# One strided tensor_reduce in place of six additions behind a per-head convolution

## What was changed

The rows of `z` become 8 channels wide, with no tail; the products of the fifth block of pairs are written by two instructions of 128x128 elements in place of one of 128x256; and one `tensor_reduce` over the eight rows writes `aT`. The two additions that GpSimd made in two heads go, and so does the clearing of `z`. `junk` gets a tile of its own.

```diff
-        z = sb("z", [P, LB, 8, HW], F32)
-        ze = sb("ze", [P, LB, 2, HC // 2], F32)
+        z = sb("z", [P, LB, 8 * HC], F32)
+        junk = sb("junk", [P, L], mybir.dt.bfloat16)
...
-            nc.gpsimd.memset(z[:, :, :, :], 0.0).then_inc(zeroed, 1)
...
-                V.tensor_tensor(over(z[:, 0, 0, 0:1], [ZS, LB], [HW, 3], [1, HC]),
+                V.tensor_tensor(over(z[:, 0, 0:1], [ZS, LB], [HC, 3], [1, HC]),
                                 over(psA[:, 0, HC:HC + 1], [512, LB], [HC, 3], [1, HC]),
                                 over(qd, [QS, LB], [B, 3], [1, HC]), ALU.mult)
-                V.tensor_tensor(over(z[:, 0, 3, 0:1], [ZS, LB], [HW + B, 4], [1, HC]),
+                V.tensor_tensor(over(z[:, 0, 3 * HC:3 * HC + 1], [ZS, LB], [HC + B, 4], [1, HC]),
                                 over(yv, [512, LB], [HC, 4], [1, HC]),
                                 over(q, [QS, LB], [0, 4], [1, HC]), ALU.mult)
-                V.tensor_tensor(over(z[:, 0, 7, HC // 2:HC], [ZS, LB], [HC // 2, 2], [1, HC // 2]),
-                                over(psA[:, 0, 4 * HC:4 * HC + 1], [512, LB], [0, 2], [1, HC // 2]),
-                                over(q, [QS, LB], [HC // 2, 2], [1, HC // 2]), ALU.mult).then_inc(conv_used, 1)
+                y4 = over(psA[:, 0, 4 * HC:4 * HC + 1], [512, LB], [B, HALF], [1, B])
+                V.tensor_tensor(over(z[:, 0, 7 * HC + HC // 2:7 * HC + HC // 2 + 1], [ZS, LB], [B, HALF], [1, B]),
+                                y4, over(q, [QS, LB], [B, HALF], [1, B]), ALU.mult)
+                V.tensor_tensor(over(z[:, 0, 4 * HC:4 * HC + 1], [ZS, LB], [HC + B, HALF], [1, B]),
+                                y4, over(qT[:, 0, s, HC // 2:HC // 2 + 1], [QS, LB], [B, HALF], [1, B]),
+                                ALU.mult).then_inc(conv_used, 1)
...
-                z8, tail = z[:, :, :, 0:HC], z[:, :, :, HC:HW]
-                link(V.tensor_tensor(z8[:, :, 0:4], z8[:, :, 0:4], z8[:, :, 4:8], ALU.add))
-                if not tail_on_pool:
-                    link(V.tensor_tensor(ze[:, :, :, :], tail[:, :, 4:6], tail[:, :, 6:8], ALU.add))
-                link(V.tensor_tensor(z8[:, :, 0:2], z8[:, :, 0:2], z8[:, :, 2:4], ALU.add))
-                if not tail_on_pool:
-                    link(V.tensor_tensor(ze[:, :, 0, :], ze[:, :, 0, :], ze[:, :, 1, :], ALU.add))
-                a = aT[:, :, s * HC:(s + 1) * HC]
-                link(V.tensor_tensor(a, z8[:, :, 0], z8[:, :, 1], ALU.add))
-                if tail_on_pool:
-                    dve.wait_ge(tail_summed, 2 * (n - HG + TAILS + 1))
-                V.tensor_tensor(a[:, :, 0:HC // 2], a[:, :, 0:HC // 2], ze[:, :, 0, :], ALU.add)\
-                    .then_inc(head_summed, 1)
+                V.tensor_reduce(aT[:, :, s * HC:(s + 1) * HC], z[:, :, :].rearrange("p l (t c) -> p l c t", t=8),
+                                AX.X, ALU.add).then_inc(head_summed, 1)
```

More of the change, by code:

```diff
@@ L124, in xattn_ffn @@
         xl = ct[:, 2:4, :].rearrange("p a l -> p (a l)").bitcast(F16).rearrange("p (t l) -> p t l", t=NT)
-        junk = ze[:, :, :, :].rearrange("p a b c -> p (a b c)").bitcast(mybir.dt.bfloat16)
         xf = qn
@@ L191, in xattn_ffn @@
         conv_used = sem("conv_used")
-        tail_summed = sem("tail_summed")
         head_summed = sem("head_summed")
@@ L218, in xattn_ffn @@
         BEFORE = 3
-        TAILS = 2
         EARLY = BEFORE + HG + 2
@@ L369, in low_products @@
                 nc.gpsimd.tensor_tensor(kv[:, par, 1, :], prod[:, :], kv[:, par, 0, :], ALU.subtract).then_inc(kv_lo, 1)
[L371 to L379, removed]
             pool.wait_ge(ctx_placed, 4)
@@ L394, in _ @@
                     head(s + 2, s + 2)
-                if s >= HG - TAILS:
-                    sum_tail(s)
                 low_weights(BEFORE + s - 1)
@@ L515, in terms @@
                 dve.wait_ge(conv_done, n + 1)
+                if not isinstance(n, int) or n:
+                    dve.wait_ge(head_summed, n)
                 if s == 0:
@@ L519, in terms @@
                 qd = qT[:, 0, s, B:B + 1]
-                QS, ZS = HG * HW, 8 * HW
-                V.tensor_tensor(over(z[:, 0, 0, 0:1], [ZS, LB], [HW, 3], [1, HC]),
+                QS, ZS, HALF = HG * HW, 8 * HC, CH // 2
+                V.tensor_tensor(over(z[:, 0, 0:1], [ZS, LB], [HC, 3], [1, HC]),
                                 over(psA[:, 0, HC:HC + 1], [512, LB], [HC, 3], [1, HC]),
                                 over(qd, [QS, LB], [B, 3], [1, HC]), ALU.mult)
-                V.tensor_tensor(over(z[:, 0, 3, 0:1], [ZS, LB], [HW + B, 4], [1, HC]),
+                V.tensor_tensor(over(z[:, 0, 3 * HC:3 * HC + 1], [ZS, LB], [HC + B, 4], [1, HC]),
@@ L527, in terms @@
                                 over(yv, [512, LB], [HC, 4], [1, HC]),
                                 over(q, [QS, LB], [0, 4], [1, HC]), ALU.mult)
-                V.tensor_tensor(over(z[:, 0, 7, HC // 2:HC], [ZS, LB], [HC // 2, 2], [1, HC // 2]),
-                                over(psA[:, 0, 4 * HC:4 * HC + 1], [512, LB], [0, 2], [1, HC // 2]),
-                                over(q, [QS, LB], [HC // 2, 2], [1, HC // 2]), ALU.mult).then_inc(conv_used, 1)
-            def sum_terms(n, s, tail_on_pool=False):
-                dve.wait_ge(conv_used, n + 1)
-                z8, tail = z[:, :, :, 0:HC], z[:, :, :, HC:HW]
-                link(V.tensor_tensor(z8[:, :, 0:4], z8[:, :, 0:4], z8[:, :, 4:8], ALU.add))
-                if not tail_on_pool:
-                    link(V.tensor_tensor(ze[:, :, :, :], tail[:, :, 4:6], tail[:, :, 6:8], ALU.add))
-                link(V.tensor_tensor(z8[:, :, 0:2], z8[:, :, 0:2], z8[:, :, 2:4], ALU.add))
-                if not tail_on_pool:
-                    link(V.tensor_tensor(ze[:, :, 0, :], ze[:, :, 0, :], ze[:, :, 1, :], ALU.add))
-                a = aT[:, :, s * HC:(s + 1) * HC]
-                link(V.tensor_tensor(a, z8[:, :, 0], z8[:, :, 1], ALU.add))
-                if tail_on_pool:
-                    dve.wait_ge(tail_summed, 2 * (n - HG + TAILS + 1))
-                V.tensor_tensor(a[:, :, 0:HC // 2], a[:, :, 0:HC // 2], ze[:, :, 0, :], ALU.add)\
-                    .then_inc(head_summed, 1)
@@ L551, in post, with sum_terms @@
+            def sum_terms(n, s):
+                dve.wait_ge(conv_used, n + 1)
+                V.tensor_reduce(aT[:, :, s * HC:(s + 1) * HC], z[:, :, :].rearrange("p l (t c) -> p l c t", t=8),
+                                AX.X, ALU.add).then_inc(head_summed, 1)
             def post(G, slot_x):
@@ L674, in _ @@
             split_low(1, 1)
-            dve.wait_ge(zeroed, 2)
             for s in range(HG):
@@ L680, in _ @@
                 unpack(BEFORE + s)
-                sum_terms(s, s, s >= HG - TAILS)
+                sum_terms(s, s)
             dve.wait_ge(down_in, 16)
@@ L1133, in _ @@
                 unit(last_group, t)
-LINKS = 107
+LINKS = 67
 _INS = ['x', 'ctx_2048', 'L0_xattn_ssm_kernel', 'L0_xattn_D', 'L0_ffn_gate_up_packed', 'L0_ffn_gate_up_scales',
```

## The computation

```
# _L0_xattn_ref, k = v = ctx, q = layernorm(x)
kv = jnp.einsum('bhil,bhjl->bijhl', k_, v_)
y = irfft(rfft(kv) * rfft(ssm_kernel))[..., :L]
out = y + kv * D
out = jnp.einsum('bijhl,bhil->bjhl', out, q_)

x = x + _L0_xattn_ref(ctx_2048, ctx_2048, _layernorm(x), ssm_kernel, D, 8)
x = x + _L0_ffn_ref(_layernorm(x), ...)     # silu(gate) * up, down, then y / rms
```

## The kernel as it stood

| | before |
|---|---|
| time, median of 3 runs | 671.04 us |
| profiled execution's own time (its span) | 670.8 us |
| TensorE busy | 541.7 us (81%) |
| VectorE busy | 536.5 us (80%) |
| ScalarE busy | 237.8 us (35%) |
| GpSimd busy | 204.2 us (30%) |
| chain that ended last | VectorE 45%, TensorE 31%, issue 10% |

### Its profile

The page is one execution under the profiler, slowest core; times in us unless marked ns, Lnnn a source line. Parts: engine busy times, 40 slices in busy tenths (PEclk is TensorE's granted clock), DMA queues, the critical chain, the costliest instruction groups (busy, mean ns, idle before and its releaser), DMA issues.

```text
span 670.8 us, 8830 instructions
## 1 busy us (share of the span) xinstructions
PE 541.7 (81%) x3130; PEld 306.2 (46%) x3130; DVE 536.5 (80%) x1041; ACT 237.8 (35%) x399; POOL 204.2 (30%) x122
## 2 busy tenths in 40 slices
PE   1464465455987789999899889998998899999995
PEld 1343244343554445554455545544554455444442
DVE  7699999999889998695899997858999978422232
ACT  2524644565643322135522121355221213422200
POOL 3473564453375875000333420003344200000000
PEclk9767777755988999999999999999999999999998
DMA  8200002002100100005111000052110000200001
GB/s 178 56 17 27 22 16 80 0 1 50 45 17 18 30 17 16 1 1 172 49 32 32 17 16 2 0 168 51 31 31 16 16 0 1 63 1 1 0 17 47
DMA packets 19504, 22.72 MB, mean 34 GB/s; under 512 B 4554, under 2 KB 13258, under 8 KB 19466
## 3 DMA queue, kind: packets, MB, share of 16 engines
q1 hardware_dynamic: 17162, 18.06, 10.3%
q10 hardware_dynamic: 2304, 4.20, 2.2%
HBM read 17.97 MB, written 4.28 MB: 33 GB/s over the span
## 4 chain that ended last, share of the span: by engine, by line
DVE 45%; PE 31%; issue 10%; ACT 5%; POOL 4%; DMA 2%; SPq 1%; ACTq 0%; DVEq 0%; POOLq 0%
PE psF L1045 15%; PE psF L1033 11%; DVE z L538 9%; DVE hT L627 6%; DVE z L526 5%; PE psA L990 4%; DVE z L541 3%; DVE z L522 3%; DVE ze L540 3%; DMA ct<-in_ctx_dram 2%; DVE hT L631 2%; DVE xlT L628 2%; DVE hT L644 2%; DVE aT L545 2%; DVE z L530 1%
## 5 line engine op out<-in xcount | busy, mean ns | idle before, releaser
L1033 PE MATMUL psF<-xlT,wgu 128*128 128x512 f16 x1056 | 236.0, 382 | 8.5 <-ACT wd L757 8.5
L990 PE MATMUL psA<-kv,toe 128*128 128x288 f16 x960 | 142.8, 313 | 66.8 <-POOL kv L369 29.3
L1033 PEld LDWEIGHTS psF<-xlT,wgu 128*128 128x128 f16 x1056 | 103.8, 99 | 130.5 <-issue 13.2
L990 PEld LDWEIGHTS psA<-kv,toe 128*128 128x128 f16 x960 | 99.5, 106 | 110.5 <-issue 53.1
L329 POOL TENSOR_TENSOR prod<-kT 128x1024 f32<-128x1024 f32 x32 | 79.5, 2484 | 227.8 <-ACT kT L757 116.3
L1045 PE MATMUL psF<-wd,hT 128*128 128x512 f16 x528 | 115.6, 379 | 0.0
L1045 PEld LDWEIGHTS psF<-wd,hT 128*128 128x128 f16 x528 | 51.5, 98 | 60.9
L757 ACT ACTIVATE hT<-sg 128x512 f16<-128x512 f32 x44 | 27.8, 632 | 133.4 <-DVE sg L638 133.4
L538 DVE TENSOR_TENSOR z<-z 128x1024 f32<-128x1024 f32 x32 | 69.4, 2170 | 0.3
L757 ACT ACTIVATE kv<-prod 128x1152 f16<-128x1152 f32 x32 | 37.2, 1161 | 87.2 <-POOL prod L332 87.2
L638 DVE SCALAR_TENSOR_TENSOR sg<-psF,cst,sg 128x512 f32<-128x512 f32 x44 | 32.8, 746 | 34.9 <-PE psF L1033 30.2
(11 more groups left out here) (121 smaller groups left out, 554.7 us busy)
## 6 DMA issues: line engine op xcount, KB each, us to landing
toe<-toe_scratch SPq DMA_DIRECT2D x32, 256.0 KB, 3.2
ct<-in_ctx_dram SPq DMA_DIRECT2D x16, 256.0 KB, 4.4
xt<-in_x_dram SPq DMA_DIRECT2D x16, 256.0 KB, 4.7
out_dram<-xt ACTq DMA_DIRECT2D x16, 256.0 KB, 2.9
xlT<-_ffn_gate_up_packed_dram SPq DMA_DIRECT2D x1, 704.0 KB, 9.4
packed_d<-n_L_ffn_down_packed_dram SPq DMA_DIRECT2D x1, 352.0 KB, 6.9
toe_scratch<-aT SPq DMA_DIRECT2D x1, 80.0 KB, 6.1
aT<-_L_xattn_ssm_kernel_dram SPq DMA_DIRECT2D x1, 64.0 KB, 1.9
```

What stands on the lines that cost most here:

```text
L990: last = T.matmul(psA[:, l, 0:NP_], toe[:, par, a, (l - m) * P:(l - m + 1) * P], kv[:, par, b, m * NP_:(m + 1) * NP_], start=(m == 0 and i ...
L1033: last = T.matmul(psF[:, 2 * par + which, :], wgu[:, a, k, c0:c0 + P], xlT[:, b, k, :], start=(k == 0 and i == 0), stop=(k == LB - 1 and i ...
```

## Forecast, written ahead of the run

The prediction took VectorE to bound the kernel while heads are convolved. Gains of 5 us (first group), 10 (second) and 18 (third and fourth) sum to 33, so 671 - 33 = 638 us, range 625 to 656 us.

## On the chip

Faster: a run takes 4.6% less time than it did.

The changed kernel takes 641.1 us, median of four runs (640.35 to 642.39), against 671.17 us for the kernel before, measured beside it. The ratio is 0.9535, with a 95% interval of 0.9502 to 0.9569. The profiled execution after took 640.6 us.

The account below looks back on a forecast made before the run.

Parts of the forecast that it names:

- VectorE bounds the heads, and the additions suffer from GpSimd: Head convolutions: VectorE busy 39.31 of 40 us in the third group; first addition 2.17 us on average against 1.2 with GpSimd quiet.
- GpSimd doesn't slow the reduce: Sum of eight rows in each head: the new reduce was assumed to take no longer because of GpSimd's work.
- The reduce at 2.29 us: Sum of eight rows in each head: the strided reduce of 2048 elements was taken to cost the contiguous row's 2.29 us.
- The relief of VectorE: VectorE's work in the heads: some 2.5 us less a head, some 80 us in all, most of it not cashable.
- The third and fourth group, 9 us each, until TensorE is the bound: Heads of these groups: TensorE idle 4.6 of 40 us, 1.2 us a head, bound near 9.2 us; 18 us in all.
- The second group, 10 us from TensorE's idle time: Heads of the second group: TensorE idle 11.4 of 80 us, of which 10 us were taken as gain.
- The first group, 5 us of gain: Heads of the first group: unslowed additions of about 3.3 us a head, so 0.8 us gained over six heads.
- The sum of 33 us: Whole kernel: the gains of all four groups together, nothing elsewhere, taking 671 us to 638 us.
- The rival: Reduce in all 32 heads: 256-byte stride makes it 6.9 us, 1.5 us more a head, near 715 us; slower given 0.05.

## Looking back

### Why the prediction was right, and where a part of it was not

**The main cause of the outcome (671.2 to 641.1 us)** is that VectorE's sum of eight rows (`z`, behind each head's convolution) was on the path in three of four groups and was lengthened there by GpSimd's products, which VectorE's additions had to wait out; the change makes it shorter and independent of GpSimd, until TensorE is the bound. In the third group a head took 10.47 us on VectorE before, and takes 8.85 us on TensorE after. Three measurements show the parts. With all additions and tails kept, but GpSimd's long product cut to a quarter in the third and fourth group, these two groups ran at 8.85 us a head too and the kernel took 655.4 us. With the layout without tails alone, and three additions in place of the reduce, it took 648.6 us. So of the 30 us the layout, which takes the tail additions and the final one away, is enough for about 23, and the reduce on top of it brings the rest; what the reduce would bring without the layout was not run. The two causes overlap, because TensorE's work ends the gain by either. What waiting for GpSimd costs shows with the layout kept: three additions that take 2.33 us by themselves gave 648.6 us, and a reduce that reads neighbouring values, takes 2.28 us and is not held up gave 636.0 us.

**VectorE bounds the heads, and the additions suffer from GpSimd: right for the second to fourth group.** In the third, the first addition took 3.26 us beside a GpSimd product of 2.62 us and 1.72 beside one of 1.08 us; both times it ended about 1.1 us behind GpSimd's instruction. The Trainium skill states this for VectorE instructions with two inputs in SBUF against GpSimd instructions that read SBUF (page "SBUF — State Buffer", section "Who interferes with whom": one fully blocks until the other is through), and the traces agree.

**"GpSimd doesn't slow the reduce": right.** It took 3.63 to 3.76 us in all 32 heads, with GpSimd busy or idle. The same section of the Trainium skill says that on this chip a `tensor_reduce` never contends, which these durations bear out.

**The reduce at 2.29 us: wrong in size; it took 3.73.** The contiguous row was taken for a strided one. With the eight values next to each other, or 8 bytes apart, the same reduce took 2.28 us, and at 16 bytes 3.85. The relief of VectorE was forecast at 2.5 us a head and 80 us in all. The additions took 153.4 us and the reduce takes 118.7; the split product costs 0.56 us in place of 0.42. That is about 0.94 us a head, and VectorE's busy time fell by 29.4 us. The 2.5 us rest on the average of 4.8 us of additions a head; they took 3.3 us in the first group, 5.7 to 7.9 us for six heads of the second, and 5.5 us for six of the third and of the fourth. The Trainium skill has a reason (page "SBUF — State Buffer", section "Door 1: The DMA port swizzle": lines of 16 bytes, where "each access that crosses to a new line pays a penalty"). The runs agree with lines of 16 bytes, but where that page of the Trainium skill counts a distance of four float32 values as free, it cost the full price here.

**The third and fourth group, 9 us each, until TensorE is the bound: right,** 8.5 each. The bound was put near 9.2 us a head, 1.2 us less than before, for all eight heads; it is 8.85 us, 1.6 us less, and only five of the eight steps from head to head were shortened by so much, so two errors of size nearly cancel. The step stood although the reduce is longer, since only 1.6 us a head could be taken before TensorE became the bound. That is in part luck: VectorE was just under the bound, and in the head shown in the timeline it idled 0.20 us. With a reduce 1.45 us shorter, its values next to each other, the period stayed at 8.85 us, so TensorE is the bound there.

**The second group, 10 us from TensorE's idle time: too small.** It gave 13.8 us. TensorE's idle time there fell from 11.5 to 0.4 us, where the prediction took 10 of 11.4. That leaves 2.7 us, in which TensorE counts as busy, so that idle time alone did not show them. Of these, 1.7 us are the clock in one pair of 24 matmuls of the feed-forward layer. Kernel before: the window (columns as in the windows above, the granted clock is the 0.83), then this pair and a later one:

```profile
200.00:210.00 10.00, 7.70 (x39) 3.98 (x38) 9.76 (x21) 4.13 (x6) 5.95 (x5) 0.83 0.09 26
...
205.22 7.03 PE L1033 MATMUL psF<-xlT,wgu 128*128 128x512 f16 x24 [2.30 <-ACT wd L757]
...
231.58 5.34 PE L1033 MATMUL psF<-xlT,wgu 128*128 128x512 f16 x24 [2.46 <-ACT wd L757]
```

The first of them took 7.03 us: within that window the clock was at its lower level, 1.2 GHz, from 206 to 209.5 us, behind a wait of 2.30 us. The same pair took 5.34 us after the change, with no wait before it and the clock granted in full. The wait alone doesn't explain the clock, since the later pair had one of 2.46 us before it and ran at the full clock; why the clock fell once is open. The last 1.0 us was not taken apart.

**The first group, 5 us of gain: wrong; it lost 1.8 us** (and 1.3 were won ahead of it). Two steps failed. One is the size of the reduce: six additions took 3.3 us there, uncontended, and the reduce takes 3.7, so on VectorE nothing was left to gain. The other is that VectorE, busy all the time there, is what sets the pace, so that every microsecond off it counts. The steady period (third to seventh head) was 12.42 us before, with six additions; 12.41 with the shorter layout and three, 2.3 us; 12.41 with the reduce of neighbouring values, 2.28 us; and 12.64 with the 3.7 us reduce. A load that changes by a microsecond without moving the period is not the bound. Only the first two heads followed it: from the first to the eighth head the group took 87.0 us before, 85.3 with three additions, 84.9 with the fast reduce and 88.8 with the slow one. The traces point to a ring from the unpacking of the weights over ScalarE's scaling and split to GpSimd's products and back to the unpacking, whose small instructions take 2.2 us in place of 0.27 while GpSimd works; only the periods are measured, the ring is read from the timeline. The slow reduce leaves one more of the unpacking instructions behind GpSimd's last, which is part of the 0.23 us a head that it lost; the rest is open.

The sum of 33 us thus came to 30 because errors cancel: about 4 us too little for the second group and 7 too much for the first, with 1.3 us won at the start and 1 us too much for the third and fourth. The rival, that the distance of 256 bytes makes the reduce run at a third of the speed (6.9 us, 715 us in all), did not come: the distance made it 1.6 times as long. Its price was also too small for its own figures: 6.9 us and 0.17 for the split product, less 5 us of additions, is 2.1 us a head and not 1.5.

### What to carry to other kernels

Before removing work from an engine that shows as busy, ask of each long instruction what it would take alone: one that takes 3.2 us where its shortest is 1.2 is waiting, and the cure can be another form of the operation as well as less of it. An engine busy in every slice can still be paced by a ring through other engines; compare the period between runs, not the busy share. A gain stops at the next bound, so a forecast for each stage from the next engine's work per turn (here 3.67 + 5.18 us) is better than the sum of what is removed; and when a reduction is laid out, let the values of one sum lie next to each other, or in twos, if the writer can place them so (what that would cost the writing instructions was not run here).

### What the runs showed of the hardware

- A float32 `tensor_reduce` of 128x2048 into 256 sums took 2.28 us with its values 4 or 8 bytes apart, and 3.73 to 3.85 us at 256 or 16 bytes: a step between 8 and 16 bytes, and no higher price at 256 than at 16.
- 256 sums of 8 took no more than 4 sums of 512: 2.28 and 2.29 us.
- TensorE's granted clock in the second group of the kernel before was at the lower of its two levels from 206 to 209.5 us (0.83 on average from 200 to 210), behind a wait of 2.30 us, and a pair took 7.03 us in place of 5.34; behind waits of 2.46 and 2.37 us in the same group it stayed at 1.00. In the changed kernel it was 1.00 from 200 to 210 us.
- Three float32 additions of 1024, 512 and 256 elements took 2.33 us a head with GpSimd quiet and 4.5 to 6.7 us beside it; the reduce took 3.63 to 3.69 us with GpSimd quiet and 3.73 to 3.76 beside it.
- The tensor_scalar instructions of the unpacking (128x128 int32) took 0.27 us alone and 2.2 to 2.3 us when they began beside a GpSimd product or subtraction of about that length.
